# Down projection of the routed experts with the 176 inner rows taken as 128 and 48 instead of 88 and 88

## The edit

The hidden rows' 176 inner positions were transposed as two blocks of 88. Now they are a block of 128 and one of 48, which is padded with 16 zero columns to 64. The high part of the second block stands on partitions 0 to 63 of one operand, and its low part on partitions 64 to 127 of the same operand; the weights of these rows are stored twice, on partitions 0 to 47 and 64 to 111. One matmul over the 128 partitions then gives high by high and low by high. The down projection has five matmuls a tile; VectorE's low part is two subtractions a tile.

```diff
-                nc.scalar.copy(hp_hi[:, ring(j)], slot[j % 2][2][0:NB, 0:D].rearrange("p (b n) -> p b n", b=2))\
+                nc.scalar.copy(h_hi[:, ring(j), D:2 * D], slot[j % 2][2][:, 0:D])\
                     .then_inc(hphi_ok, 1)
...
-                nc.vector.tensor_tensor(hp_lo[:, ring(j)], slot[j % 2][2][0:NB, 0:D].rearrange("p (b n) -> p b n", b=2),
-                                        hp_hi[:, ring(j)].bitcast(F32), ALU.subtract).then_inc(hplo_ok, 1)
+                nc.vector.tensor_tensor(hp_lo[:, ring(j)], slot[j % 2][2][:, 0:P],
+                                        hp_hi[:, ring(j)].bitcast(F32), ALU.subtract)
+                nc.vector.tensor_tensor(hp_both[R:P, ring(j)], slot[j % 2][2][0:R, P:D],
+                                        hp_both[0:R, ring(j)].bitcast(F32), ALU.subtract).then_inc(hplo_ok, 1)
...
+            nc.vector.memset(hp[:, :, F2:FP], 0.0)
...
-                for b in range(2):
-                    last = nc.tensor.transpose(slot[j % 2][2][0:NB, b * P:b * P + P], hp[:, j % 2, b * NB:(b + 1) * NB],
+                for b, n in enumerate((P, R)):
+                    last = nc.tensor.transpose(slot[j % 2][2][0:n, b * P:b * P + P], hp[:, j % 2, b * P:b * P + n],
                                                ident[:])
...
-                for b in range(2):
-                    add(y, hp_hi[:, ring(j), b], w_hi[0:NB, cols[b]], start=b == 0)
-                    add(y, hp_hi[:, ring(j), b], w_lo[0:NB, cols[b]])
+                add(y, hp_hi[:, ring(j)], w_hi[:, cols[0]], start=True)
+                add(y, hp_hi[:, ring(j)], w_lo[:, cols[0]])
+                add(y, hp_both[0:R, ring(j)], w_lo[0:R, cols[1]])
                 pe.wait_ge(hplo_ok, j + 1)
-                for b in range(2):
-                    last = add(y, hp_lo[:, ring(j), b], w_hi[0:NB, cols[b]], stop=b == 1)
+                add(y, hp_lo[:, ring(j)], w_hi[:, cols[0]])
+                last = add(y, hp_both[:, ring(j)], w_hi[:, cols[1]], stop=True)
                 last.then_inc(yd_ok, 1)
```

More of the change, by code:

```diff
@@ L53 @@
 WT = 3 * D
-NB = F2 // 2
+REST = F2 - P
+FP = P + R
 WU = KD * 2 * F2
@@ L196, in program @@
         xp_hi, xp_lo = [a[:, :, 0:D].rearrange("p r (k n) -> p r k n", k=KD) for a in (h_hi, h_lo)]
-        hp_hi, hp_lo = [a[0:NB, :, D:2 * D].rearrange("p r (b n) -> p r b n", b=2) for a in (h_hi, h_lo)]
+        hp_hi, hp_both = [h_hi[:, :, D + b * P:D + (b + 1) * P] for b in range(2)]
+        hp_lo = h_lo[:, :, D:D + P]
         sp_ = sb("sp_", [P, 2, F2], F32)
-        hp = sb("hp", [P, 2, F2], F32)
+        hp = sb("hp", [P, 2, FP], F32)
         yp = sb("yp", [P, 3, D], F32)
@@ L822, in hidden @@
                     dve.wait_ge(ht_ok, j - 1)
-                nc.vector.tensor_tensor(hp[:, j % 2], sp_[:, j % 2], slot[j % 2][1][:, F2:2 * F2],
+                nc.vector.tensor_tensor(hp[:, j % 2, 0:F2], sp_[:, j % 2], slot[j % 2][1][:, F2:2 * F2],
                                         ALU.mult).then_inc(hp_ok, 1)
@@ L1088 @@
     wx[:, :, :WU] = up.reshape(E2, P, WU)
-    proj = np.asarray(inputs["L0_ffn_expert_proj"]).reshape(E2, D, 2, NB)
-    wx[:, :NB, WU:] = proj.transpose(0, 3, 2, 1).reshape(E2, NB, WD)
+    proj = np.asarray(inputs["L0_ffn_expert_proj"]).transpose(0, 2, 1)
+    wx[:, :, WU:WU + D] = proj[:, :P]
+    for at in (0, R):
+        wx[:, at:at + REST, WU + D:] = proj[:, P:]
     gate = np.zeros((P, KD, NG), np.float32)
```

## What the kernel has to compute

```python
h1 = einsum('nc,efc->enf', xf, expert_fc1)        # 8 experts, c = 256, f = 176
h2 = einsum('nc,efc->enf', xf, expert_fc2)
h = silu(h1) * h2
out_e = einsum('enf,ecf->enc', h, expert_proj)    # the down projection
y = einsum('ne,enc->nc', combine, out_e)          # each token uses its 2 best experts
shared = silu(xf @ shared_fc1.T) * (xf @ shared_fc2.T) @ shared_proj.T
y = y + sigmoid(xf @ shared_gate_w.T) * shared
```

## Where the time went without the edit

| What | Value |
|---|---|
| Time, median of 3 runs (lowest, highest) | 201.69 us (201.05, 203.31) |
| Span of the profiled execution | 200.4 us |
| TensorE matmul busy | 164.9 us, 82% |
| VectorE busy | 148.5 us, 74% |
| ScalarE busy | 80.7 us, 40% |
| GpSimd busy | 96.7 us, 48% |
| Chain that ended last, by engine | TensorE 58%, VectorE 23%, issue 7%, DMA 4%, ScalarE 4%, GpSimd 1% |
| Stretch of the routed tiles (first scatter to last) | 135.47 to 181.37 us |

### One profiled run, no edit

How to read it: one execution, slowest core, us unless ns; L and a number is a source line. 1 busy time by engine, 2 the same in 40 slices (tenths; PEclk the granted TensorE clock), 3 DMA queues, 4 the chain that set the end, 5 groups by cost and what they waited for, 6 DMA issues and landing times.

```text
span 200.4 us, 3385 instructions
## 1 busy us (share of the span) xinstructions
PE 164.9 (82%) x1078; PEld 150.5 (75%) x1078; DVE 148.5 (74%) x330; ACT 80.7 (40%) x165; POOL 96.7 (48%) x92
## 2 busy tenths in 40 slices
PE   3568999999399995099769984999999998999900
PEld 3456989999399884099659773999999987998900
DVE  2487988769998689986999996376657544761994
ACT  2157665747143536034345323054344343312810
POOL 5442256336405009703333327747777777653270
PEclk9978999999879999679966999699999999999985
DMA  4614233270551300095000003332232333201924
GB/s 145 224 52 139 71 109 88 73 236 14 183 171 15 113 0 0 0 276 206 0 0 0 0 3 100 97 95 79 81 104 93 89 87 109 102 3 35 360 76 157
DMA packets 9425, 18.96 MB, mean 95 GB/s; under 512 B 1759, under 2 KB 4832, under 8 KB 9410
## 3 DMA queue, kind: packets, MB, share of 16 engines
q1 hardware_dynamic: 7202, 13.65, 21.1%
q0 software_dynamic: 2208, 5.12, 8.8%
HBM read 14.56 MB, written 5.11 MB: 98 GB/s over the span
## 4 chain that ended last, share of the span: by engine, by line
PE 58%; DVE 23%; issue 7%; DMA 4%; ACT 4%; POOL 1%; SPq 1%; DVEq 0%; ACTq 0%
PE slot L883 36%; PE y L883 14%; DVE xn L602 6%; DVE h_lo L620 3%; DVE xs L860 3%; DMA xs<-x_in_dram 3%; DVE work L774 3%; PE slot L935 3%; DVE xr L658 2%; PE slot L1019 2%; PE slot L913 2%; DMA rows_out<-yp,row 1%; DVE st L583 1%; ACT work L502 1%; POOL xr L424 1%
## 5 line engine op out<-in xcount | busy, mean ns | idle before, releaser
L418 POOL TENSOR_TENSOR w_lo<-stage,w_hi 128x1216 fp32r<-128x1216 f32 (+1 forms) x12 | 28.1, 2346 | 35.0 <-ACT w_hi L468 35.0
L502 ACT ACTIVATE work<-slot 128x512 f32<-128x512 f32 (+1 forms) x28 | 16.8, 598 | 44.8 <-PE slot L883 44.8
L774 DVE TENSOR_TENSOR work<-work,slot 128x512 f32<-128x512 f32 (+1 forms) x28 | 19.1, 684 | 14.0 <-ACT work L502 11.1
L424 POOL DMA_INDIRECT xr<-rows_in,src x23 | 22.7, 987 | 13.8 <-DVE src L767 7.1
L448 POOL DMA_INDIRECT rows_out<-yp,row x23 | 23.0, 1002 | 11.0 <-issue 6.7
L481 ACT CAST h_hi<-work 128x512 fp32r<-128x512 f32 (+1 forms) x28 | 17.3, 616 | 20.4 <-DVE work L774 20.2
L620 DVE TENSOR_TENSOR h_lo<-work,h_hi 128x512 fp32r<-128x512 f32 (+1 forms) x28 | 23.2, 828 | 2.2 <-ACT h_hi L481 1.7
L883 PE MATMUL slot<-w_hi,h_hi 128*128 (+1 forms) x78 | 24.0, 319 | 0.0
L883 PE MATMUL slot<-w_lo,h_hi 128*128 (+1 forms) x78 | 23.3, 311 | 0.0
L883 PE MATMUL y<-w_hi,h_hi 88*128 (+1 forms) x78 | 21.8, 306 | 0.0
L537 ACT ACTIVATE sp_<-slot 128x176 f32<-128x176 f32 x23 | 7.3, 317 | 31.6 <-PE slot L883 31.6
(11 more groups left out here) (138 smaller groups left out, 430.9 us busy)
## 6 DMA issues: line engine op xcount, KB each, us to landing
stage<-wx_dram SPq DMA_DIRECT2D x8, 608.0 KB, 4.4
stage<-ws_dram SPq DMA_DIRECT2D x6, 384.0 KB, 3.1
stage<-rows_out SPq DMA_DIRECT2D x3, 512.0 KB, 4.6
xs<-x_in_dram SPq DMA_DIRECT2D x4, 256.0 KB, 4.5
stage<-ctx_t_dram SPq DMA_DIRECT2D x4, 256.0 KB, 5.7
rows_in<-xn SPq DMA_DIRECT2D x2, 512.0 KB
out_dram<-xs SPq DMA_DIRECT2D x4, 256.0 KB, 2.2
xr<-rows_out SPq DMA_DIRECT2D x1, 512.0 KB, 6.8
```

The source lines that it names most:

```text
L418: nc.gpsimd.tensor_tensor(lo, raw, hi.bitcast(F32), ALU.subtract).then_inc(lo_ok, 1)
L424: nc.gpsimd.indirect_dma_start(out=xr[:, j % RX], out_offset=None, in_=rows_in, in_offset=bass.IndirectOffsetOnAxis(ap=src[:, j:j + 1].bit ...
L502: nc.scalar.activation(sg[rows(u), u % 2], s[0][0:n], ACT.Silu).then_inc(silu_ok, 1)
L774: nc.vector.tensor_tensor(hf[rows(u), u % 2], sg[rows(u), u % 2], b[rows(u)], ALU.mult).then_inc(drained, 1)
```

## Expected

TensorE and GpSimd were taken to compete for the limit. Of TensorE's 2.7 us, 2.0 us would become waiting and 0.7 us remain, counted as 0.4 us, with VectorE's extra mostly idle: 201.4 us, range 200.3 to 202.5.

## On the chip

Run time went up by 1.7%.

| | Kernel before | Changed kernel |
|---|---|---|
| Median (lowest, highest), 20 runs each | 203.07 us (200.30, 204.15) | 206.05 us (203.17, 207.65) |
| Ratio, 95% interval | | 1.0172 (1.0129 to 1.0214) |
| Span of the profiled execution | 200.4 us | 205.4 us |
| Chain that ended last, TensorE's share | 58% | 63% |

The change made the kernel slower by 1.7% (1.3 to 2.1), and the forecast of 201.4 us (200.3 to 202.5) missed.

A forecast was written before the change was run, and what follows sets the result against it.

The forecast's parts named there:

- the price of what stays: Down projection on TensorE: one matmul fewer in each of 23 tiles, at 0.118 us each, takes off 2.7 us.
- The waits for GpSimd: Routed tiles: TensorE, 2.11 us a tile, outruns GpSimd's scatters, 2.60 us apart, then stands still once three result buffers fill.
- Little gain from the matmul left out: Routed tiles: 17 tiles' 2.0 us becomes waiting, six tiles' 0.7 us is TensorE's again; 0.4 us counted.
- the size: VectorE's low part: two half-width subtractions cost 0.15 to 0.2 us more a tile than the one of 411 ns.
- the idle time: VectorE in the routed tiles: the extra 0.15 to 0.2 us a tile falls mostly in its idle time.
- the strongest way to a slower kernel: Last seven tiles: VectorE's copies become the limit, 7 x 0.2 = 1.4 us, giving 203.1 us; slower by over 1%: 0.07.
- The range: Whole kernel's time: 200.3 to 202.5 us around 201.4 us; chance of staying within 1% 0.86.

## Looking back

### Why the prediction was wrong

**The main cause.** One of the five new matmuls of a tile's down projection takes 64 rows and stands between matmuls over 128 rows. TensorE lost 0.98 - 5 x 0.118 = 0.39 us a tile at the two changes of height, more than the 0.118 us of the matmul that was saved. The five matmuls took 0.98 us where six had taken 0.71, and a tile took 2.37 us of TensorE instead of 2.11. The stretch of the routed tiles, from the first gather to the shared expert's last part, grew from 60.3 to 64.6 us. With this one matmul run over all 128 rows, behind the wait for the low parts, and everything else of the change kept, the five took 0.59 us and that stretch was 60.9 and 61.1 us in two profiles. With one of the six matmuls of the kernel before cut from 88 to 64 rows, and nothing else touched, that kernel became 4.0% slower (3.2 to 4.8). With the changed kernel's 64-row matmul issued twice, side by side, its stretch grew by 2.67 us, which is the plain price of 23 more matmuls: the loss comes with the change, not with the rows.

The Trainium skill ("TensorEngine Tiling (Array Packing)", section "Tiling Modes", with its part "Key Properties") states that changing the tiling mode, not just the tile, drains TensorE, and lists 64 rows as a mode beside 128. The trace of the changed kernel fits this: the weight loads of the 64-row matmul and of the one behind it each began after an idle time of 0.13 us, where the other loads of the down projection began with none. That TensorE changed its mode there, no row shows; the runs show the price of the change of height.

**The step that failed** is the price of what stays. The prediction said that the change "takes one matmul from each of 23 tiles, 23 x 0.118 = 2.7 us of TensorE", and so took the remaining five at 0.118 us each. They came to 0.98 us, not 0.59. The price of 0.118 us had been read from a row in which all six had 88 rows; the diff's third matmul had a height that the row did not contain. The kernel before does hold 64-row matmuls, in a unit of the shared expert, but side by side in blocks, where the change of height comes once a block and not in every tile. Its timeline shows the price where such a block follows a 128-row matmul: the last of 128 rows starts at 188.83 us, the first of 64 at 189.04, the next at 189.26 and 189.38, or 0.21 and 0.22 us apart at the border and 0.12 us within the block. The prediction did not read these rows.

**The waits for GpSimd: right, but no longer the limit.** The prediction said that TensorE runs ahead of GpSimd's 2.60 us a tile and loses the lead again in waits for scatters. In the kernel before that is so. Starts of its down projections, from TensorE's timeline:

```profile
162.69 0.36 PE L883 MATMUL y<-w_hi,h_hi 88*128 x1
...
165.22 0.38 PE L883 MATMUL y<-w_hi,h_hi 88*128 x1
...
167.67 0.38 PE L883 MATMUL y<-w_hi,h_hi 88*128 x1
...
170.55 0.38 PE L883 MATMUL y<-w_hi,h_hi 88*128 x1
...
172.73 0.36 PE L883 MATMUL y<-w_hi,h_hi 88*128 x1
```

They are 2.53, 2.45, 2.88 and 2.18 us apart instead of 2.11: 1.6 us of waiting. A slower TensorE pays this back: 23 tiles x 0.26 us = 6.0 us, less 1.6, is 4.4 us, and the traces show 4.25 us more. So the waits that TensorE had before hid a quarter of the loss.

**Little gain from the matmul left out: borne out.** The prediction counted 0.4 us for going from six matmuls to five, since most of it would become waiting. With all five matmuls over 128 rows, at 0.59 us as meant, the stretch of the routed tiles was 0.55 and 0.77 us longer than with six, and the time 1.0053 of that of before (0.9996 to 1.0109). The 2.7 us saved on TensorE went into waiting: by the starts of its down projections, TensorE waited 4.3 and 4.5 us in the two profiles, against 1.6, and the scatters stayed 2.60 us apart while gathers stood between them. With VectorE's second subtraction left out as well, the stretch was 0.29 us shorter than with six, one profile on either side.

**VectorE: the size was right, the idle time only in part.** The prediction took two subtractions to cost 0.15 to 0.2 us more a tile than one, mostly in idle time. Their durations came to 0.28 + 0.28 us against 0.41, or 0.15 us more. With all five matmuls over 128 rows TensorE waited for the second one, 0.9 and 0.8 us in all in two profiles, at four tiles each. In the chain of the first profile it stands twice behind a landed scatter, where VectorE copies the result and forms the next product and low parts in order. Leaving it out shortened the stretch by 0.84 and 1.06 us, by the traces; the timed median did not fall (202.59 against 202.12 us), and the intervals of the ratios overlap. The prediction named VectorE as the strongest way to a slower kernel, 1.4 us. The time did move to that side, but not in this way: in the changed kernel TensorE never waited for a subtraction.

**The range** was too narrow on another count. It was laid around a median of three runs, 201.69 us; twenty runs of the same kernel gave 203.07 us, and ahead of the routed tiles the granted clock differs from run to run (0.93 and 1.00, 12 to 50 us, in two profiles of the changed kernel). Laid around 203.07 us the range would still have missed 206.05 us. The sum as written, 201.69 less 0.4 us, is 201.3 us; the forecast's other 0.1 us has no term.

### What to carry to other kernels

Price a matmul with its neighbours, not by itself: where a slice shrinks to 64 rows among taller ones, look in the trace for a row where that height meets another before taking the mean of its line. Where the operand has rows to fill (zeros or a harmless product), try the height of the neighbours; here the matmul over 128 rows cost 0.118 us, as its neighbours did, and the loss of 0.39 us a tile was gone. And before saving work on an engine, see who it waits for: at 2.11 us a tile against GpSimd's 2.60 there was little to win.

### What was not expected of the hardware

- A matmul over 64 rows between taller ones cost 0.39 us more a tile with the one behind it, at the granted clock of 1.00, though it took in fewer rows. Heights of 88 and 128 rows mixed without a loss: where the kernel before goes from an 88-row down projection to a 128-row up projection, the first weight load starts 0.12 us ahead of its matmul (150.68 and 150.80 us), as within the down projection. No experiment here tried other heights.
- A change of width cost nothing in the one place where the kernel makes it. The second transpose of the hidden rows went from 88 to 64 columns of weights, behind one of 128, and the pair of transposes kept its 0.22 us in the chain.
- Loads and matmuls of one height overlapped in the down projections: loads started with the matmul ahead of them. The Trainium skill ("TensorE: Matmul & The Clock Gate", section "Part 3: Packing small matmuls — row/col tiling") states that a weight load overlaps with matmuls in flight only when its row group differs; the same section also lets a load into the background weight buffer be pulled ahead. The first of these does not hold for the rows here, with 0 us idle ahead of loads of the same height and 0.13 us ahead of those of another, and the measurement decides. Whether the buffer is the reason, no run here shows.
